# Row-tiled products ahead of the first two score products in TensorE's routing step

### Which function is being tuned?

```python
# attention: 32 query heads on 8 key heads of 8 numbers, 64 keys in a sequence
scores = jnp.einsum('bkgsd,bktd->bkgst', qh, kh) / scale
weights = jax.nn.softmax(scores, axis=-1)
out = jnp.einsum('bkgst,bktd->bkgsd', weights, vh)
x = x + out                                      # q = layernorm(x), k = v = ctx
# experts
h = layernorm(x)
shared = sigmoid(h @ gate.T) * ((silu(h @ sg.T) * (h @ su.T)) @ sd.T)
top_vals, top_idx = lax.top_k(softmax(h @ router_w.T), 8)
x = x + shared + sum_of_the_eight_experts(h, top_vals / sum(top_vals))
```

### Which lines change?

In TensorE's step, the two score products that stood first now stand behind the eight row-tiled products. No operation, wait or tile changes.

```diff
             for s in range(T + LAG):
                 a, b, c, d, e = (now(s, n) for n in range(5))
-                if b is not None:
-                    scores(b, 0)
-                    scores(b, 1)
                 if c is not None:
                     pe.wait_ge(*dve_m.past(c, "sum"))
                     if c >= 1:
                         pe.wait_ge(*act_v.past(c - 1, "copy"))
                         pe.wait_ge(*dve_o.past(c - 1, "attn"))
                         pe.wait_ge(*act_t.past(c - 1, "t3"))
                     for n in range(2):
                         for j in range(4):
                             r = slice(32 * j, 32 * j + 32)
                             mm = pe.matmul(ps_t[j][:, n * G * S:(n + 1) * G * S], keys[c % 2][r, n, j, :],
                                            q_m[r, n, :, :], start=True, stop=True)
                             if n == 1:
                                 mm.then_inc(*pe_t.up(f"t{j}"))
+                if b is not None:
+                    scores(b, 0)
+                    scores(b, 1)
                 if b is not None:
                     scores(b, 2)
                     scores(b, 3)
```

### Where does the old version spend its time?

The page is one execution under the profiler, slowest core; times in us unless marked ns, Lnnn a source line. Parts: engine busy times, 40 slices in busy tenths (PEclk is TensorE's granted clock), DMA queues, the critical chain, the costliest instruction groups (busy, mean ns, idle before and its releaser), DMA issues. The chain is left out here.

```text
span 546.9 us, 15349 instructions
## 1 busy us (share of the span) xinstructions
PE 438.9 (80%) x2918; PEld 328.0 (60%) x2919; DVE 353.9 (65%) x1706; ACT 321.3 (59%) x986; POOL 321.1 (59%) x346
## 2 busy tenths in 40 slices
PE   2789999999998642398999989998998998707876
PEld 1345444444444321297888888887888888605654
DVE  4647877777777443086777777777777776613664
ACT  2446675676766431176777767776776777504453
POOL 4001777777777767057777777777777777710000
PEclk9969999999999765599999999999999999957999
DMA  8755776888887323466666666666666554009995
GB/s 290 275 173 196 240 249 212 296 272 308 277 286 266 112 98 107 114 176 200 191 192 204 184 200 190 184 200 183 188 192 194 171 145 108 0 13 362 401 396 212
DMA packets 72641, 112.93 MB, mean 206 GB/s; under 512 B 13002, under 2 KB 56218, under 8 KB 72608
## 3 DMA queue, kind: packets, MB, share of 16 engines
q1 hardware_dynamic: 53360, 74.21, 44.4%
q0 software_dynamic: 15360, 34.66, 17.4%
q10 hardware_dynamic: 3888, 3.67, 2.0%
HBM read 66.85 MB, written 54.00 MB: 221 GB/s over the span
## 5 line engine op out<-in xcount | busy, mean ns | idle before, releaser
L810 POOL DMA_INDIRECT results<-experts_made,experts_goes x192 | 187.0, 974 | 75.2 <-DVE experts_junk L915 31.3
L748 POOL DMA_INDIRECT lists<-route_row,route_pos x128 | 128.0, 1000 | 84.2 <-DVE acc L637 47.8
L867 PE MATMUL experts_ps_gu<-w_gu,experts_rows_t 128*128 x768 | 125.8, 287 | 0.0
L867 PEld LDWEIGHTS experts_ps_gu<-w_gu,experts_rows_t 128*128 128x128 f32 x768 | 101.5, 192 | 5.2 <-issue 1.1
L889 ACT COPY experts_rows_t<-experts_ps_t 128x256 f32<-128x256 f32 x192 | 71.7, 374 | 43.9 <-PE experts_ps_t L859 43.9
L859 PE MATMUL experts_ps_t<-ident,experts_rows 128*128 128x128 f32 x384 | 75.0, 278 | 15.6 <-DMA experts_rows<-lists 15.6
L900 ACT COPY experts_made<-experts_ps_o 128x256 f32<-128x256 f32 x192 | 71.4, 372 | 25.5 <-PE experts_ps_o L877 16.3
L876 PE MATMUL experts_ps_o<-w_dn,experts_hid_hi 128*128 x192 | 73.0, 380 | 6.1 <-DVE experts_hid_lo L921 4.6
L430 PE MATMUL route_ps_s<-route_keys,route_q_t 128*128 128x512 f32 x128 | 66.1, 641 | 3.1 <-DVE route_mx L551 2.2
L853 PE MATMUL experts_ps_h<-ident,experts_hid 128*128 128x128 f32 x192 | 53.3, 278 | 13.2 <-DVE experts_hid_lo L921 4.2
L1001 PE MATMUL combine_ps<-got,diag 128*128 128x256 f32 x160 | 40.6, 406 | 27.0 <-DMA got<-results 19.2
(11 more groups left out here) (136 smaller groups left out, 639.7 us busy)
## 6 DMA issues: line engine op xcount, KB each, us to landing
experts_rows<-lists SPq DMA_DIRECT2D x192, 136.0 KB
got<-results SPq DMA_DIRECT2D x32, 512.0 KB, 7.4
lists<-route_filler SPq DMA_DIRECT2D x8, 1088.0 KB, 6.1
route_dn_in<-in_down SPq DMA_DIRECT2D x16, 512.0 KB
w_gu<-in_gate_up SPq DMA_DIRECT2D x16, 512.0 KB
results<-experts_made,experts_goes POOLq DMA_INDIRECT x192
route_keys<-in_keys SPq DMA_DIRECT2D x64, 32.0 KB
route_vals<-in_vals SPq DMA_DIRECT2D x16, 128.0 KB, 2.2
```

Of the source, the lines that this page charges most:

```text
L748: pool.indirect_dma_start(out=lists, out_offset=bass.IndirectOffsetOnAxis(ap=pos[u][:, j:j + 1], axis=0), in_=row[u][:, :], in_offset=None ...
L810: pool.indirect_dma_start(out=results, out_offset=bass.IndirectOffsetOnAxis(ap=goes[u][:, 0:1], axis=0), in_=made[u][:, :], in_offset=None ...
L867: mm = pe.matmul(ps_gu[1 - b][:, :], rows_t[1 - b][:, c, :], w_gu_flat[:, bass.ds(e + c * P if c else e, P)], start=c == 0, stop=c == CH - 1)
```

### How long did it take before?

| what | us |
|---|---|
| median of 3 runs (lowest, highest) | 546.72 (546.58, 549.18) |
| the profiled execution's own time | 548.84 |
| its span | 546.9 |
| one step in the middle of routing (`q_m` starts at 51.36 and at 61.84) | 10.48 |
| busy from 50 to 180 us, of 130 us: TensorE | 119.76 |
| VectorE | 101.87 |
| ScalarE | 86.19 |
| GpSimd | 98.99 |

### Did it help?

The kernel now needs 4.5% more time.

The changed kernel took 571.57 us (median of 4 runs, 570.26 to 573.58) against 546.69 us of the kernel before, run beside it: a ratio of 1.0453 with a 95% interval of 1.0424 to 1.0481. It is slower by 24.9 us. The profiled execution took 570.26 us, its span 568.3 us.

The account below looks back on a forecast made before the run. No engine is full; a 10.48 us routing step is one chain from engine to engine. Thirteen full steps at 1.75 us plus 2 us for the two before make 25 us, or 572 us, between 565 and 580.

Parts of the forecast that it names:

- would have to wait for `attn`: TensorE, routing stage: row-tiled products overwrite the bank `attn` reads; moved to the front they can't start before about 97.25.
- the first maximum would start about 2.2 us later: VectorE, routing stage: first score product ends near 99.35, so the first maximum starts about 2.2 us later than 97.19.
- the release: TensorE's start of the row-tiled products after `attn` ends: `attn` reads until 97.14, products start no earlier than about 97.25.
- VectorE works through its queue in order: VectorE, routing stage: its whole queue stands behind the first maximum, which comes about 2.2 us later.
- 0.57 us wait for ScalarE ahead of `shift`: VectorE ahead of `shift`: its 0.57 us wait for ScalarE absorbs some of the first maximum's delay.
- ScalarE's exponentials start earlier: ScalarE: row-tiled products about 0.7 us earlier let its exponentials start earlier, so `hid` comes some 1.6 us later.
- a faster kernel of 537 us: Strongest other side: ScalarE's chain freed, VectorE's delay swallowed, 0.7 us less in 14 steps; faster by over 0.5%: 0.03.
- third and fourth score products would come about 2 us later: TensorE: these need the first two maxima; about 2 us later, with `hid`'s transpose, shared product and VectorE's wait for it.
- The step: One full routing step, 10.48 us before, lengthens by 1.75 us; thirteen such steps are counted.
- The two steps ahead of them: The two steps before the thirteen full ones: 2 us more in all.

### Why was the prediction right, and where its sizes were off?

The prediction was 572 us, between 565 and 580; the kernel took 571.57 us.

The main cause of the measured outcome is a wait that had been hidden. The row-tiled products fill four PSUM banks, and one of them is the bank from which VectorE reads the turned values of an older tile (an operation called `attn`). In the kernel before, 1.88 us of score products stood between the transposes that fill this bank and the row-tiled products, and VectorE was done by then; with the row-tiled products in front, TensorE stands idle for 1.11 us in 15 steps, where it did in one, the scores come behind that, and VectorE's first maximum waits 2.50 us for them. A step of the pipeline took 12.38 us in place of 10.48. With the turned values in another bank, so that this wait is gone and the new order stays, the kernel took 553.99 us, 1.0114 of the time before and not 1.0453: 1.18 of the 1.90 us of a step came from the wait. The other 0.72 us remain while the row-tiled products, 1.15 us of TensorE, stand ahead of the first score product. The same bank with the old order lost nothing (545.46 us).

- That the row-tiled products would have to wait for `attn` was read from the one step of the kernel before that has no scores ahead of them, which showed 1.1 us. It measured 1.11 us a step. The Trainium skill's page "PSUM — Partial Sum Buffer", section "PSUM bank collisions raise a hardware error", asks for semaphores that guard PSUM by bank and quadrant, or more simply by bank; the wait in the trace is a guard by bank. What happens without it no run here shows.
- That the first maximum would start about 2.2 us later, and VectorE's whole queue with it: it starts 2.45 us later, counted from the transposes. A term of the sum that was mis-sized is the release: from the end of `attn` to the row-tiled products I allowed some 0.1 us (97.14 to 97.25), and it measured 0.26 us (104.97 to 105.23). So I counted TensorE as idle for 0.96 us (96.29 to 97.25), although the one step that showed the wait beforehand had 1.1 us. The other 0.1 us lies behind the release: from the start of the row-tiled products to the first maximum I allowed 2.14 us, and it measured 2.24 us (105.23 to 107.47).
- That VectorE works through its queue in order, so that `acc` (the residual sum), which needs nothing from the scores, stands behind the maximum: with the first maximum moved behind this work, the kernel took 559.95 us, and 0.98 of the 1.90 us of a step came back. The Trainium skill's page "PSUM — Partial Sum Buffer", section "Engine vs sequencer instructions", says that the queues of ScalarE, VectorE and GpSimd are strictly first in, first out; the trace agrees, with 2.50 us of idle VectorE ahead of work whose input was ready.
- That a part would be absorbed in VectorE's 0.57 us wait for ScalarE ahead of `shift` (a term of the norm): that wait is gone after the change, `shift` starting right behind the second maximum.
- That the row-tiled products, about 0.7 us earlier, would let ScalarE's exponentials start earlier, which was also the way named to a faster kernel of 537 us: counted from the transposes, the row-tiled products start 0.54 us earlier (1.77 against 2.31 us) and the first of four exponentials 0.57 us (2.90 against 3.47 us). But ScalarE then waited 2.15 us for VectorE's `mv` (mean and variance), and the second exponential started 1.70 us later than before (6.24 against 4.54 us). So nothing was won there.
- That the third and fourth score products would come about 2 us later, and with them the transpose of `hid` (the shared expert's inner values) and the shared product: the fourth waits 0.71 us for the second maximum, the transpose of `hid` starts 2.21 us later than before (7.56 against 5.35 us), and the shared product 1.89 us later (8.37 against 6.48 us).
- The step: 1.75 us was the term for each of thirteen full steps. It was taken between a delay of 1.6 and one of 2 us and not added up from rows, and it measured 1.88 us in the mean. From the third `q_m` sum (the maxima added to the queries, once a step) to the last, thirteen steps, the kernel before took 136.06 us (41.33 to 177.39) and the kernel after 160.51 us (39.64 to 200.15): 24.45 us, against the 22.75 us forecast. The two steps ahead of them were forecast at 2 us; against the kernel with the old order and the turned values in another bank, whose clock stayed full there, they measured 1.80 us (20.31 against 18.51 us from the first `q_m` sum to the third).

These terms make 26.25 us, and the medians differ by 24.9. For the medians the difference is not settled. In the profiled pair, where the spans differ by 21.4 us (568.3 - 546.9), the stretches add up to it: 0.62 us more ahead of the first `q_m` sum (19.33 against 18.71), 2.31 us less from there to the third (20.31 against 22.62), 24.45 us more in the thirteen steps, and 1.36 us less behind the last sum (368.15 against 369.51). In that early stretch the profiled execution of the kernel before ran at half the clock (0.50 from 26 to 34 us) and that of the kernel after did not (1.00); the old order with the other bank, at full clock, took 18.51 us there and not 22.62.

The mechanism was foreseen, but the close hit of the total is in part luck. The step was taken 0.13 us too short, 1.7 us over thirteen steps, and the time that other stretches gave or took, which went the other way, was not reckoned.

### What carries over to other kernels?

A wait that shows no idle time in a profile is not free to move: look at what stands between it and the work that raises its semaphore, here 1.88 us of products that covered a 1.11 us wait, and look for a step in which that cover is missing, such as the tail of a pipeline, for it shows the price beforehand. Two tiles that share a PSUM bank bind the order of the engines that write and read it; where the order is to change, move the bank first. Here that gave back 1.18 of the 1.90 us of a step. The wait of this kernel stands ahead of all eight row-tiled products, though only those that fill `ps_t[1]` write the bank that `attn` reads; whether a wait ahead of these alone would save time is not shown by any run here. And before a product is delayed on one engine, look at what the consumer's queue holds behind it: one score product kept in front was enough to keep the time (546.49 us), because the first maximum then stayed where it was.

### What did the runs show of the hardware?

TensorE's granted clock can fall in the same early stretch in one execution and not in another. The stretch from 24 to 36 us (start and length; busy time of TensorE, its weight loads, VectorE, ScalarE and GpSimd with counts; granted clock; DMA share; GB/s) in the kernel before, and then in the kernel with the old order and the other bank:

```profile
24.00:36.00 12.00, 10.53 (x40) 4.85 (x40) 5.97 (x10) 3.67 (x7) 0.00 (x0) 0.57 0.51 153
```

```profile
24.00:36.00 12.00, 9.85 (x60) 4.98 (x60) 8.66 (x16) 6.66 (x15) 0.00 (x0) 1.00 0.63 197
```

The 0.57 is a mean: the granted clock was 1.00 of full speed (2.4 GHz) up to 24 us, 0.50 (1.2 GHz) from 26 to 34 us, and 1.00 again from 36 us. TensorE completed 40 matmul instructions in these 12 us, and at 1.00 throughout it completed 60. Two score products took 3.34 us in the one and 1.88 us in the other. Both order TensorE's work alike, and in both TensorE had stood idle shortly before, for 2.17 and 2.52 us, while it waited for VectorE's maxima. In the kernel with one score product ahead of the row-tiled products the clock was 0.50 from 26 to 34 us too, after an idle time of 1.96 us. So the length of this idle time alone does not tell when the clock falls. The traces show one execution of each kernel, and how often it happens is open.
